# The experts' last layers in fp16 halves, and two banks for their middle layers

## What was changed

The last layer's input `h2` is written twice by ScalarE, as an fp16 high half and as fp32, and VectorE subtracts the one from the other for the low half. The last layer becomes twelve fp16 products of 128 x 128 in place of four fp32 ones. Its weights are split in two halves with the others, ahead of the stage. The middle layers' results alternate between the banks `b6` and `tr_ps`. The last layer is issued at step e+4, so there are twelve steps; VectorE accumulates at step e+5 and does the first layer's subtraction last in each step.

```
-EXPERT_FILL = (0, 1, 1, 0, 1, 0, 1, 1, 0, 1, 0)
+EXPERT_FILL = (0, 1, 1, 0, 1, 0, 1, 1, 0, 1, 0, 0)
...
-        experts_stage = sup[:, NT - 2 * E:, :]
+        experts_stage = sup[:, NT - 3 * E:, :]
...
+        h2_16 = [union16[:, i, 2 * BT:].rearrange("p (k t) -> p k t", k=2) for i in range(3)]
...
# TensorE
             def expert_mid(a, e):
                 n = E * a + e
                 wait(pe, p2["h1_lo"], n + 1)
-                wait(pe, p2["h2"], n)
-                three(b6[:], experts16, E + e, h16[e % 3]).then_inc(p2["w2_ps"], 1)
+                wait(pe, p2["h2"], n - 1)
+                three((b6, tr_ps)[e % 2][:], experts16, E + e, h16[e % 3]).then_inc(p2["w2_ps"], 1)
             def expert_out(a, e):
                 n = E * a + e
-                wait(pe, p2["h2"], n + 1)
+                wait(pe, p2["h2_lo"], n + 1)
                 wait(pe, p2["acc"], C * (n - 1))
                 bk = (b2, b7)[e % 2]
+                hid16, w = h2_16[e % 3], experts16[:, 2 * E + e]
                 for c in range(C):
-                    ins = mm(bk[:, c * D:(c + 1) * D], h2[e % 2][:, c * P:(c + 1) * P], pc("ewo", e * D, (e + 1) * D))
+                    o, t = bk[:, c * D:(c + 1) * D], slice(c * P, (c + 1) * P)
+                    mm(o, hid16[:, 0, t], w[:, 0], start=True, stop=False)
+                    mm(o, hid16[:, 0, t], w[:, 1], start=False, stop=False)
+                    ins = mm(o, hid16[:, 1, t], w[:, 0], start=False, stop=True)
                 ins.then_inc(p2["wo_ps"], 1)
...
-                    for e in range(E + 3):
+                    for e in range(E + 4):
...
-                        if e >= 3:
-                            expert_out(a, e - 3)
+                        if e >= 4:
+                            expert_out(a, e - 4)
                         fill(EXPERT_FILL[e])
# ScalarE
                     if e >= 2:
-                        n = E * a + e - 2
+                        k, n = e - 2, E * a + e - 2
+                        src = (b6, tr_ps)[k % 2][:]
                         wait(act, p2["w2_ps"], n + 1)
-                        wait(act, p2["wo_ps"], n - 1)
-                        A(h2[e % 2][:], b6[:], ACT.Relu, ...).then_inc(p2["h2"], 1)
+                        wait(act, p2["wo_ps"], n - 2)
+                        A(h2_16[k % 3][:, 0], src, ACT.Relu, ...).then_inc(p2["h2_hi"], 1)
+                        wait(act, p2["h2_lo"], n - 1)
+                        A(h2[k % 2][:], src, ACT.Relu, ...).then_inc(p2["h2"], 1)
# VectorE: the order of a step
-                for step in range(E + 3):
-                    if step < E:
-                        (the first layer's subtraction, of expert step)
+                for step in range(E + 5):
+                    if 3 <= step < E + 3:
+                        e, n = step - 3, E * a + step - 3
+                        wait(dve, p2["h2"], n + 1)
+                        wait(dve, p2["h2_hi"], n + 1)
+                        V.tensor_tensor(h2_16[e % 3][:, 1], h2[e % 2][:], h2_16[e % 3][:, 0], ALU.subtract).then_inc(p2["h2_lo"], 1)
...
-                    if step >= 3:
-                        e = step - 3
+                    if step >= 5:
+                        e = step - 5
                         wait(dve, p2["wo_ps"], E * a + e + 1)
                         (the four accumulations of expert e)
...
+                    if step < E:
+                        (the first layer's subtraction, of expert step)
```

More of the change, by code:

```diff
@@ L188, in build @@
         x2_stage = side[:].rearrange("p (e j s) d -> p e j s d", e=2, j=GJ)
-        experts_stage = sup[:, NT - 2 * E:, :]
-        experts16 = par[:, COL["ew1"][0]:COL["ew2"][1]].bitcast(F16).rearrange("p (e k d) -> p e k d", e=2 * E, k=2)
+        experts_stage = sup[:, NT - 3 * E:, :]
+        experts16 = par[:, COL["ew1"][0]:COL["ewo"][1]].bitcast(F16).rearrange("p (e k d) -> p e k d", e=3 * E, k=2)
         union16 = union[:].bitcast(F16)
         h16 = [union16[:, i, 0:2 * BT].rearrange("p (k t) -> p k t", k=2) for i in range(3)]
+        h2_16 = [union16[:, i, 2 * BT:].rearrange("p (k t) -> p k t", k=2) for i in range(3)]
         ident_h = union16[:, 3, 0:P]
@@ L238, in build @@
         names2 = ("z_sb mlp_ps h mg_ps xm x3 xt_ps xt_sb xt_hi xt_lo gl_ps lg mx sub ex sum rcp gate gt_ps gt_sb gb_ps gb "
-                  "g16 w1_ps h1 h1_hi h1_lo w2_ps h2 wo_ps acc").split()
+                  "g16 w1_ps h1 h1_hi h1_lo w2_ps h2 h2_hi h2_lo wo_ps acc").split()
         p2 = {n: sem("p2_" + n) for n in names2}
@@ L692, in _ @@
             pe.wait_ge(p1["x2"], C * NB)
-            pe.wait_ge(experts_loaded, 32)
+            pe.wait_ge(experts_loaded, 16)
             pe.wait_ge(experts_split, 2)
@@ L751, in iter2 @@
                     wait(pe, p2["xt_hi"], a)
+                    wait(pe, p2["h2"], E * a)
                     transposes(lambda c: xhat[:, c, :], tr_ps, C, p2["xt_ps"])
@@ L887, in iter1 @@
                 if isinstance(b, int) and b == NB:
-                    act.dma_start(experts_stage, par_in[:, ew:ew + 2 * E * D].rearrange("p (e d) -> p e d", e=2 * E)).then_inc(experts_loaded, 16)
-                    act.dma_start(par[:, ew + 2 * E * D:], par_in[:, ew + 2 * E * D:]).then_inc(experts_loaded, 16)
+                    act.dma_start(experts_stage, par_in[:, ew:].rearrange("p (e d) -> p e d", e=3 * E)).then_inc(experts_loaded, 16)
                 wait(act, p1["zt_ps"], 4 * a)
@@ L996, in iter2 @@
                     if e >= 2:
-                        n = E * a + e - 2
+                        k, n = e - 2, E * a + e - 2
+                        src = (b6, tr_ps)[k % 2][:]
                         wait(act, p2["w2_ps"], n + 1)
-                        wait(act, p2["wo_ps"], n - 1)
-                        A(h2[e % 2][:], b6[:], ACT.Relu, scale=bn_s[:, E + e - 2:E + e - 1], bias=bn_f[:, E + e - 2:E + e - 1]).then_inc(p2["h2"], 1)
+                        wait(act, p2["wo_ps"], n - 2)
+                        A(h2_16[k % 3][:, 0], src, ACT.Relu, scale=bn_s[:, E + k:E + k + 1], bias=bn_f[:, E + k:E + k + 1]).then_inc(p2["h2_hi"], 1)
+                        wait(act, p2["h2_lo"], n - 1)
+                        A(h2[k % 2][:], src, ACT.Relu, scale=bn_s[:, E + k:E + k + 1], bias=bn_f[:, E + k:E + k + 1]).then_inc(p2["h2"], 1)
             act.wait_ge(prep_pool, 8)
@@ L1312, in iter1 @@
                 if isinstance(b, int) and b == NB:
-                    dve.wait_ge(experts_loaded, 32)
+                    dve.wait_ge(experts_loaded, 16)
                     V.tensor_copy(experts16[:, :, 0], experts_stage).then_inc(experts_split, 1)
@@ L1431, in iter2 @@
                             V.tensor_tensor(xb, rows4(b3), xb, ALU.add).then_inc(p2["gb"], 1)
+                    if step < E:
+                        n = E * a + step
+                        wait(dve, p2["h1"], n + 1)
+                        wait(dve, p2["h1_hi"], n + 1)
+                        V.tensor_tensor(h16[step % 3][:, 1], h1[step % 2][:], h16[step % 3][:, 0], ALU.subtract).then_inc(p2["h1_lo"], 1)
             def expert_parts():
```

## What the kernel has to compute

```
w  = softmax(mean(x) @ Wr + br)
h  = relu(bn1(x @ W1[e] + b1[e]))      # 128 -> 128
h  = relu(bn2(h @ W2[e] + b2[e]))      # 128 -> 128
y  = h @ Wo[e] + bo[e]                 # 128 -> 128
out = x + sum over e of w[e] * y
```

## The kernel as it stood

| | |
|---|---|
| time, median of 3 (range) | 1089.01 us (1088.93 to 1089.98) |
| time of the profiled execution, its span | 1090.16 us, 1088.5 us |
| granted TensorE clock, mean | 0.979 of full speed |
| busy over the span: PE, DVE, ACT, POOL | 1016.4, 682.4, 556.1, 253.2 us |
| 905 to 950 us, of 45.00: PE, DVE, ACT busy | 44.65, 21.48, 21.18 us |
| 1065 to 1088 us, of 23.00: PE, DVE, ACT busy | 16.33, 14.11, 13.57 us |
| last expert's last layer, block after block | every 44.5 us (910.32 and 1043.77, three blocks apart) |
| two PE groups side by side, last layer and the next | 942.02 and 942.91: 0.89 us apart |
| PE, experts' first and middle layer at 942.91 and 943.83 | 0.92 us apart; 0.65 at 940.72 and 941.37 |

### Its profile

The page is one execution under the profiler, slowest core; times in us unless marked ns, Lnnn a source line. Parts: engine busy times, 40 slices in busy tenths (PEclk is TensorE's granted clock), DMA queues, the critical chain, the costliest instruction groups (busy, mean ns, idle before and its releaser), DMA issues.

```text
span 1088.5 us, 19164 instructions
## 1 busy us (share of the span) xinstructions
PE 1016.4 (93%) x5598; PEld 553.8 (51%) x5598; DVE 682.4 (63%) x1598; ACT 556.1 (51%) x853; POOL 253.2 (23%) x363
## 2 busy tenths in 40 slices
PE   4799999999878999999999999979999999999977
PEld 1334444444434655556565656545555655555544
DVE  5778878876436586868787785753453544534545
ACT  4566566666325363637455462524362543635536
POOL 0321222221110435353443534340001001010010
PEclk9989999999988999999999999989999999999989
DMA  9999999999689394957658494617457375574300
GB/s 370 415 417 404 389 405 390 389 395 388 258 319 383 119 356 165 358 181 289 245 218 296 180 335 153 252 56 254 156 202 239 131 231 184 182 246 139 123 10 10
DMA packets 75699, 278.47 MB, mean 256 GB/s; under 512 B 8464, under 2 KB 8464, under 8 KB 75280
## 3 DMA queue, kind: packets, MB, share of 16 engines
q1 hardware_dynamic: 74304, 270.57, 67.4%
q10 hardware_dynamic: 720, 5.38, 1.2%
q0 software_dynamic: 640, 2.10, 0.5%
HBM read 208.80 MB, written 69.21 MB: 255 GB/s over the span
## 4 chain that ended last, share of the span: by engine, by line
PE 51%; issue 7%; ACT 6%; DVE 4%; DMA 2%; POOL 1%; ACTq 0%; DVEq 0%; POOLq 0%; SPq 0%
PE b_ps L388 25%; PE acc_ps L388 22%; DMA ring<-adj_dram 2%; ACT wide L995 1%; DVE union L1414 1%; DVE halves L325 1%; PE tr_ps L388 1%; PE b_ps L588 1%; ACT L920 1%; ACT L933 1%; ACT wide L930 1%; DVE x L1248 1%; PE b_ps L541 1%; ACT wide L920 1%; PE b_ps L616 0%
## 5 line engine op out<-in xcount | busy, mean ns | idle before, releaser
L388 PE MATMUL acc_ps<-ring,feat 128*128 128x512 f16 x768 | 184.0, 383 | 1.4 <-ACT z_t L975 1.0
L325 DVE TENSOR_TENSOR halves<-ring,halves 128x1024 f16<-128x1024 f32 x128 | 151.7, 1219 | 53.5 <-ACT halves L317 53.2
L317 ACT ACTIVATE halves<-ring 128x1024 f16<-128x1024 f32 x128 | 130.6, 1049 | 50.0 <-DMA ring<-adj_dram 29.2
L388 PEld LDWEIGHTS acc_ps<-ring,feat 128*128 128x128 f16 x768 | 75.0, 99 | 87.1 <-issue 18.3
L388 PE MATMUL acc_ps<-halves,feat 128*128 128x512 f16 x384 | 93.0, 394 | 23.7 <-DVE halves L325 15.7
L388 PE MATMUL acc_ps<-halves,sup 128*128 128x512 f16 x384 | 95.4, 394 | 11.2 <-DVE halves L325 8.5
L325 DVE TENSOR_TENSOR union<-ring,union 128x1024 f16<-128x1024 f32 x64 | 87.3, 1382 | 27.5 <-ACT union L317 27.3
L388 PEld LDWEIGHTS b_ps<-par,wide 128*128 128x128 f32 x640 | 82.6, 191 | 13.8 <-issue 3.0
L388 PE MATMUL acc_ps<-ring,sup 128*128 128x512 f16 x384 | 89.1, 379 | 0.0
L388 PE MATMUL acc_ps<-union,feat 128*128 128x512 f16 x384 | 88.4, 379 | 0.3 <-DVE union L325 0.3
L388 PE MATMUL b_ps<-par,wide 128*128 128x128 f32 x640 | 85.7, 277 | 0.8 <-ACT wide L980 0.8
(11 more groups left out here) (205 smaller groups left out, 1644.7 us busy)
## 6 DMA issues: line engine op xcount, KB each, us to landing
ring<-adj_dram SPq DMA_DIRECT2D x192, 512.0 KB, 6.8
ring<-saved_halves SPq DMA_DIRECT2D x192, 512.0 KB, 5.0
saved_halves<-halves SPq DMA_DIRECT2D x96, 512.0 KB, 6.5
saved_halves<-union SPq DMA_DIRECT2D x32, 512.0 KB, 6.4
side<-x_dram SPq DMA_DIRECT2D x4, 512.0 KB, 6.6
out_dram<-x POOLq DMA_DIRECT2D x8, 256.0 KB, 4.2
x<-x_dram ACTq DMA_DIRECT2D x1, 1792.0 KB, 15.4
par<-par_dram ACTq DMA_DIRECT2D x1, 1666.5 KB, 10.2
```

The costliest lines, as they stand in the source:

```text
L317: nc.scalar.activation(buffer(ph, q)[:, 0], ring[:, q % SLOTS], ACT.Copy).then_inc(hi_done, 1)
L325: dve.tensor_tensor(buffer(ph, q)[:, 1], ring[:, q % SLOTS], buffer(ph, q)[:, 0], ALU.subtract).then_inc(lo_done, 1)
L388: return nc.tensor.matmul(o, l, r, start=start, stop=stop, **k)
```

## Expected

It took TensorE to set the pace in seven of the last stage's eight row blocks, and the chain ScalarE, VectorE, TensorE in the eighth. Sum: 1089.0 - 7.7 + 3.5 + 1.5 = 1086.3 us, range 1081 to 1093.

## On the chip

New time over old: 1.0091, so slower.

The changed kernel takes 1099.47 us (1098.94 to 1100.12), the kernel before 1089.49 us (1088.93 to 1090.85) in the runs beside it: a ratio of 1.0091, with a 95% interval of 1.0079 to 1.0103. It is slower by 10 us, 0.9%.

The account below looks back on a forecast made before the run.

Parts of the forecast that it names:

- The split before the stage: Ahead of the last stage: splitting 3072 instead of 2048 weight values a partition takes 1.7 us more, costing 1.5.
- An expert's last layer: Last stage, TensorE: twelve fp16 products take 0.66 us instead of 0.95, saving about 0.25 per expert, 2.0 per block.
- ScalarE's 32 passes per block: Last stage's expert phase: ScalarE needs 21.4 us of the 23.9 in which TensorE could end, so it just fits.
- TensorE's waits for VectorE at the sixth and eighth experts: Last stage's blocks: VectorE's fixed order delays late experts' subtractions, making TensorE wait about 1.8 us per block.
- The saving without them: Last stage, per block before TensorE's waits for VectorE: 2.9 us saved, from shorter last layers and less waiting.
- seven blocks: Last stage's blocks where TensorE sets the pace: net 1.1 us saved per block, 7.7 us less together.
- The last block: Eighth row block of the last stage: ScalarE and VectorE are the limit, ending near 1087.8 instead of 1084.3, 3.5 us more.
- The strongest way to the other side: Seven blocks: VectorE's queue makes TensorE wait 3 us, not 1.8, the gain vanishes, 1094 us; slower by over 0.2%: 0.25.

## Review

### Why the prediction was wrong

The main cause of the measured outcome is TensorE's clock. VectorE splits the experts' weights into fp16 halves (a cast, then a subtraction) just ahead of its work on an operand that TensorE waits for; with half as many weights again TensorE's wait grew from 0.53 to 2.42 us, and behind it the granted clock was 0.50 (1.2 GHz) from about 703 to 740 us, where it had been 1.00 from 703 to 720 before (and 0.78 and 0.54 in the ten microseconds after). The Mamba scan's last block, a chain with nothing to hide behind, took 7.98 us a round in place of 4.43, and the last stage began 14.0 us later. With the added part of the split moved to where nothing waits for it, the kernel took 1085.51 us in place of 1099.47; with the added part of the split left in place and ten products whose results nobody reads run by TensorE during its wait, 1086.74; and the kernel before, given nothing but a longer split, went from 1089.82 to 1103.55.

Point by point:

- **The split before the stage, forecast at 1.5 us more: 14.0. This is the step that failed.** The prediction saw that the split's two VectorE operations grow, by 1.7 us, and that they lie ahead of waiting work. It took them to cost their own length (measured: 1.90 us more, 3.65 and 1.75 in place of 2.29 and 1.21), and gave no thought to what TensorE's clock does after the wait. About 12.5 of the 14.0 us came behind the wait, at the low clock. The trace of before had the warning in it: in the same tail TensorE waits 2.05 us for VectorE, and the clock is 0.78 in the five microseconds around that wait and 0.54 in the next five. The Trainium skill has the rule in "TensorE: Matmul & The Clock Gate", Part 1: the array's clock is passed in full only while the array has lately been busy, and at half after idleness. That a wait costs more than its own length agrees with these runs: 2.42 us of it were followed by a clock of 0.50. The half rate then lasted over 30 us, although TensorE was busy by the trace for 33.60 of the 37 us from 703 to 740; there rule and measurement differ, and the measurement decides.
- **An expert's last layer, twelve fp16 products in 0.66 us in place of four fp32 ones in 0.95: right for the new ones, a little high for the old.** The twelve took 0.68. The 0.95 was read where a short product stands ahead; the usual distance in the kernel before is 0.89 (942.02 to 942.91). That makes about 1.7 us saved per block (estimated from 0.21 for seven experts and 0.27 for one), not 2.0.
- **ScalarE's 32 passes per block just fit: right.** They follow each other every 0.66 us through nearly the whole expert phase (944.50 to 957.09 without a gap), and TensorE waits for VectorE, not for them.
- **TensorE's waits for VectorE at the sixth and eighth experts: the right places, a smaller size.** By the distance of starts they cost 1.4 us a block, not 1.8 (1.07 us of it shown as idle). The saving without them was 2.7 us a block (1.34 net and the 1.4 of waits) in place of 2.9. The two misses partly cancel: seven blocks gained 9.4 us and not 7.7, as 44.4 us a block became 43.1.
- **The last block, forecast at 3.5 us more: 5.0.** The experts' part of it was right, 3.7 (32.2 us in place of 28.5). The other 1.3 came ahead of them: two last layers of the block before, with a wait of 0.44 us for VectorE between them, now stand ahead of the last block's MLP, where one stood.
- **The strongest way to the other side** that the prediction named was a wait of 3 us for VectorE's queue in every block, with 1094 us. The kernel did end slower, but by another way; inside the blocks it is faster.

With the split term at zero the sum of the other measured terms is 1089.5 - 9.4 + 5.0 = 1085.1, and the kernel with the split moved measured 1085.51, so no further term of any size is missing. The forecast had -7.7 + 3.5 = -4.2 us for these two terms and the measured sum is -9.4 + 5.0 = -4.4. That they agree so well is luck: one term missed by 1.7 us, the other by 1.5, in opposite directions.

### What to carry to other kernels

Before work is added to an engine that TensorE waits for, find the wait that it lengthens and look at the granted clock around it and at what follows: a wait in front of a chain of small products, with no independent work to fill it, can cost many times its length (here 1.9 us more of it cost 14). Setup work of a later stage (a cast, a split of weights) belongs where TensorE has long independent products queued, and not in the first gap in the program's order. If it can't be moved, giving TensorE something to do during the wait is worth a try: here that took 12.7 us off, nearly what moving the work took off (14.0).

### What the runs showed of the hardware

- One wait of 2.42 us was followed by a clock of 0.50 for the next 37 us, although TensorE was busy for 33.6 of them (the last of them also hold waits of 0.30, 1.80 and 1.01 us); a wait of 0.53, and one of 0.25, left it at 1.00. So did one of 1.03 us ahead of a strip in the kernel before (733.72): the clock was 1.00 from 730 to 740.
- The same chain of small products ran at either level. Behind the wait of 0.53 us it kept 1.00 (703 to 720 in the kernel before), behind that of 2.42 us it kept 0.50, and TensorE was never idle from 705 to 730 us.
- The low clock's beginning and end were not the same from one execution to the next. Behind a wait of 2.05 us at the end of the chain four products took 0.68 us in the kernel before and 1.19 with part of the split moved. After 3.09 us of waiting the clock was back at 1.00 by 730 us, after 2.42 us it was still 0.50 at 740. What decides when it comes back was not settled.
- Ten products whose results nobody read, 2.32 us of work in TensorE's wait, made the changed kernel 12.7 us faster.
- ScalarE's activations of 128x512, queued one behind the other, are shown with growing durations (0.78 to 0.91 us) though they start every 0.66 us: the start to start distance is what they cost.
